# One read of the states moved behind the correction products in six of eight blocks of a gated delta recurrence

## The chip, the cores and the metric

The kernel runs on one core of a Trainium2 chip. The metric is the device time of one execution in microseconds (us). Engines are TensorE (PE in the profile; PEld is its weight load), VectorE (DVE), ScalarE (ACT), GpSimd (POOL) and SyncE (SP).

## The reference

A layer norm feeds two branches, a gated linear attention and a feed-forward part with low-rank experts; their results are added to the input. Nearly all of what matters here is the recurrence of the attention, for 4 sequences of 512 tokens and 16 heads, so 64 states S of 128 x 128:

```python
def step(S, xs):
    q_t, k_t, v_t, a_t, b_t = xs
    Sk = jnp.einsum('bhvk,bhk->bhv', S, k_t)
    S = a_t[..., None] * S - (b_t[..., None] * (Sk - v_t))[..., None] * k_t[:, :, None, :]
    o_t = jnp.einsum('bhvk,bhk->bhv', S, q_t)
    return (S, o_t)
```

Here a_t is a decay for each row of the state, b_t a number for each head, and k_t, q_t, v_t come from projections, a short convolution and a SiLU. After it come a norm over each head, a gate and the output projection.

## The kernel before

Before the recurrence the kernel computes the norm, the feed-forward branch and the projections, and stores keys, queries, values and decays in device memory. Behind it, it projects the outputs. All engines have programs of their own, in an order written out by hand; each engine takes its instructions in that order, and semaphores tie the engines together.

The recurrence goes in 16 chunks of 32 tokens, and each chunk in 8 blocks (m = 0 to 7) of 4 tokens. X holds, for each token, what the state gives to its key and its query. VectorE runs through the four tokens of a block one after the other (`add`, `dec`, `weigh`, `sub`, L1096 to L1119) and ends the block with the block's weighted values (L1156, L1159). Then what the block adds to later blocks has to be taken out of X there. TensorE transposes the weighted values (`corr_transposes`, L1459), ScalarE copies them out of the accumulators (`corr_copy`, L826), TensorE multiplies them with prepared key products (`corrections`, L1471: 16, 32, 16, 64, 16, 32 and 16 matmuls for blocks 0 to 6, by the list `LEVEL`), and VectorE subtracts the result (`level_sub`, L1058) before it goes on with the next block. Block 7 ends with transposes for the next chunk.

Beside this serial part, each chunk but the last reads the states for the next chunk: 16 reads s = 0 to 15, each of four states. `READ_AT` spreads them over the blocks: none in block 0, then two, two, two, three, two, three, two. A read goes through the engines like this:

- ScalarE decays four states (`decay`, L800, four instructions)
- TensorE transposes them (`state_transposes`, L1420)
- ScalarE copies the transposes to SBUF (`state_copy`, L805)
- TensorE multiplies them with the next chunk's keys and queries (`reads_of`, L1432, eight matmul instructions in the trace, into accumulator bank 7)
- ScalarE copies the result into the next chunk's X (`read_copy`, L814). The next read waits for this copy, since bank 7 is used again.

In a block, ScalarE's order is: decay of the first read, in blocks 1, 3, 5 and 6 a copy of keys (`key_copy`, L741), decay of the second, then state copies and read copies in turn with the evacuations of key preparations (`evac`, L752), then the correction copy. TensorE's order is: for each read its state transposes, then an update of the states (`update`, L1446) or a key preparation (`prep`: L1356, L1378 or key transposes L1348), then the read; then the preparations that are left; then the correction transposes; then the corrections. A preparation can wait for VectorE's subtractions, because it writes the same banks. VectorE adds the updates to the states between two blocks (`state_add`, L1064).

SyncE moves keys, values and outputs between device memory and SBUF; GpSimd finishes the outputs of a block.

Of the kernel before, what the change touches and what calls it, by code (L numbers as in the profile page):

```python
# [82 lines left out]

GATE_AT = [[], [0, 1, 2], [3, 4, 5], [6, 7], [8, 9, 10], [11, 12], [13, 14, 15], []]
IN_LAST = [("g0", 1), ("g4", 1)]
BY_ACT = ("g2", "g0", "kt")
A_ITEMS = [x for items in PREP_AT for x in items if x[0] in BY_ACT]
D_ITEMS = [x for items in PREP_AT for x in items if x[0] not in BY_ACT]
K_ITEMS = [x for x in KEYS_AT if x]
# [4 lines left out]
def slot_pairs(s):  # L94

    u, b = divmod(s, 2)
    return 2 * (u % 2) + b, 4 * (u // 2)


def build(nc, x_tm, wqT, wkT, wvT, waT, wgT, woT, small, w_gate, w_up, w_down, a_gate, b_gate,  # L100
# [15 lines left out]
    with ExitStack() as ctx:  # L116
# [184 lines left out]
        def items_of(m, nxt):  # L301
            return [x for x in PREP_AT[m] if nxt or x in IN_LAST]

        def a_item(n, x, nxt):

            return n * NA + (A_FIRST + 1 + [y for y in A_ITEMS if nxt or y in IN_LAST].index(x))

# [290 lines left out]
        def _(act):  # L598
# [192 lines left out]
            def chunk(n, i, c, nxt, nxt2):  # L791
                d = 1 - c

                def decay(s):

                    j, g0 = slot_pairs(s)
                    act.wait_ge(s_updated, n * 16 + s + 1)
                    for gi in range(4):
                        p = 4 * (g0 + gi) + j
                        ins = nc.scalar.mul(S[:, p, :], S[:, p, :], EX[c][:, 6, p:p + 1])  # L800
                    ins.then_inc(s_scaled, 1)

                def state_copy(s):
                    act.wait_ge(tr_psum, n * 16 + s + 1)
                    nc.scalar.copy(STR[:, s % 2].rearrange("k g v -> k (g v)"), bank(6)).then_inc(tr_ready, 1)  # L805

                def read_copy(s):

                    j, g0 = slot_pairs(s)
                    act.wait_ge(rd_psum, n * 16 + s + 1)  # L810
                    if s == 0:
                        act.wait_ge(o_ready, n * NB + 1)
                    dst = X[d].rearrange("v l (g j) e t -> v j g l (e t)", j=4)[:, j, g0:g0 + 4]
                    nc.scalar.copy(dst, bank(7).rearrange("v (g l o x) -> v o g l x", g=4, l=NB, o=2)[:, j % 2]).then_inc(x_read, 1)  # L814

                def corr_copy(m):

                    L = LEVEL[m]
                    for k in range((L + 7) // 8):
                        act.wait_ge(pt_psum, n * N_PT + PT_AT[m] + k + 1)  # L820
                        if L == 32:
                            dst, src = PT32[:, 4 * k:4 * k + 4].rearrange("r g v -> r (g v)"), bank(k)
                        else:
                            w = min(64 * L, 512)
                            dst, src = PTL[:, 512 * k:512 * k + w], bank(2 + k, w)
                        nc.scalar.copy(dst, src).then_inc(pt_ready, 1)  # L826

                for m in range(NB):
                    reads = READ_AT[m] if nxt else []
                    keys = KEYS_AT[m] if nxt or m == 1 else None  # L830
                    evacs = [(x, b) for b, x in enumerate(items_of(m, nxt)) if x[0] in BY_ACT]

                    def next_evac():
                        if evacs:
                            x, b = evacs.pop(0)
                            what, w = x
                            if what == "g0":
                                act.wait_ge(r_stored, n * 128 + 64)
                            evac(what, w, b, a_item(n, x, nxt))

                    if m == 1:
                        act.wait_ge(e_in[c], i * 16 + 16)
                    if reads:
                        decay(reads[0])
                    if keys:
                        act.wait_ge(corr_full, n * 9 + 2 + m)
                        if m == 3:
                            act.wait_ge(kb_in[d], (i + c) * 16 + 16)
                        key_copy(c if m == 1 else d, *keys)
                    for k, s in enumerate(reads):  # L850
                        if k == 0 and len(reads) > 1:
                            decay(reads[1])
                        state_copy(s)
                        if k == 0 and len(reads) > 2:
                            decay(reads[2])
                        if k > 0 and m not in (1, 3):
                            next_evac()
                        read_copy(s)
                    while evacs:
                        next_evac()  # L860
                    if m < NB - 1 or nxt:
                        corr_copy(m)
                    for h in ([] if nxt else GATE_AT[m]):
                        if h == 0:
                            act.wait_ge(o_ready, n * NB)
                        act.wait_ge(gate_psum, h + 1)
                        nc.scalar.copy(GATE[:, h, :], bank(4 + h % 4)).then_inc(gate_raw, 1)
                        if h % 4 == 3:
                            gate_sigmoid(h // 4, h + 1)
# [378 lines left out]
        def _(pe):  # L1248
# [162 lines left out]
            def chunk(n, i, c, nxt, nxt2):  # L1411
# [11 lines left out]
                def reads_of(s):  # L1423
                    j, g0 = slot_pairs(s)
                    pe.wait_ge(tr_ready, n * 16 + s + 1)
                    if s == 0:
                        pe.wait_ge(kq_in[d], (i + 1 + c) * 16)
                    else:
                        pe.wait_ge(x_read, 1 + n * 16 + s)
                    for gi in range(4):  # L1430
                        p0 = 4 * (g0 + gi) + j // 2 * 2
                        ins = mm(bank(7)[:, 128 * gi:128 * (gi + 1)].rearrange("v (l x) -> v l x", l=NB), STR[:, s % 2, gi, :],  # L1432
                                 KQ[d][:, :, p0:p0 + 2].rearrange("k l p e t -> k l (p e t)"), start=True, stop=True)
                    ins.then_inc(rd_psum, 1)
# [54 lines left out]
                def prep_taken(m):  # L1489

                    for x in items_of(m, nxt):
                        if x[0] in BY_ACT:
                            pe.wait_ge(pa_done, a_item(n, x, nxt))
# [8 lines left out]
                for m in range(NB):  # L1502
                    reads = READ_AT[m] if nxt else []
                    preps = list(enumerate(items_of(m, nxt)))
                    if m == 1 or m == 3:
                        preps.reverse()
                    updates = U_AT[m] if nxt else []
                    if not reads:
                        for u in updates:
                            update(u)  # L1510
                    if m == 0 and nxt:
                        keep_awake(3)
                    for k, s in enumerate(reads):
                        state_transposes(s)
                        if k == 0 and updates:
                            update(updates[0])
                        elif preps:
                            prep(m, *preps.pop(0))
                        reads_of(s)
                    for x in preps:  # L1520
                        prep(m, *x)
                    if m == NB - 1:
                        prep_taken(m)
                    if m < NB - 1 or nxt:
                        corr_transposes(m)
                    if m == 3 and nxt:
                        update(4)
                    if m < NB - 1:
                        prep_taken(m)
                        corrections(m)  # L1530
                        for h in ([] if nxt else GATE_AT[m]):
                            if h == 0:
                                pe.wait_ge(ld_last, 16)
                                pe.wait_ge(xnT_in, 16)
                                pe.wait_ge(corr_sub, n * N_SUB + 8)
                            if h >= 4:
                                pe.wait_ge(gate_raw, h - 3)
                            gate(h, 0, 4 + h % 4)
                    elif nxt:
                        pe.wait_ge(x_read, 1 + n * 16 + 16)  # L1540
                        for hf in range(2):
                            pe.wait_ge(pt_ready, n * N_PT + PT_AT[m] + 2 * hf + 2)
                            carried(hf)
# [98 lines left out]
```

## Time and profile before

| | |
|---|---|
| three runs | 2565.31, 2570.42, 2566.15 us; median 2566.15 |
| profiled execution | span 2570.0 us (of the time around the span the page tells nothing) |
| PE busy | 2189.9 us (85%) |
| VectorE busy | 1919.8 us (75%) |
| ScalarE busy | 1284.1 us (50%) |
| GpSimd busy | 578.0 us (22%) |

Busy shares are over the whole span. Matmuls are pipelined and their ends are modelled, so a busy PE is not PE at its peak. The recurrence's chunks take the middle of the span; the time of one chunk there is the distance between the transposes of block 7 in two chunks, some 92 us.

### The profile page before, as it was taken

What the parts mean: (1) busy time and instruction counts of PE and PEld (TensorE: products, weight loads), DVE (VectorE), ACT (ScalarE), POOL (GpSimd) and SP (SyncE); (2) the same over time, 40 slices, a digit from 0 to 9 for tenths busy, and PEclk for the clock granted to TensorE, in tenths of its full rate; (3) what the DMA queues carried; (4) which work ended last, traced back from release to release, by engine and by line L of the source; (5) the groups of instructions that cost most, each with busy time, mean ns of one, the idle gap of its engine ahead of it and who ended that gap; (6) DMA issues with size and microseconds to landing.
All of it is one profiled execution on the core that took longest, in us unless ns stands there. A gap on an engine that the chain in (4) does not pass through costs nothing.

```text
span 2570.0 us, 60812 instructions
## 1 busy us (share of the span) xinstructions
PE 2189.9 (85%) x21482; PEld 1615.4 (63%) x21482; DVE 1919.8 (75%) x4383; ACT 1284.1 (50%) x2748; POOL 578.0 (22%) x577
## 2 busy tenths in 40 slices
PE   7999999999957878878887887887788786799998
PEld 4445888888846667657666666766666664344343
DVE  4222999999968889888888988988888898633324
ACT  3000778777735445445445445544544544335443
POOL 0000354444432222222222222222222222200000
PEclk9999999999968888898889889888988988899999
DMA  6000477766696455555555556555555556310210
GB/s 247 9 8 14 162 265 267 269 252 248 240 333 203 158 185 187 170 192 186 166 193 181 187 173 196 183 172 194 180 187 172 181 186 218 145 66 17 82 69 21
DMA packets 211155, 434.45 MB, mean 169 GB/s; under 512 B 47152, under 2 KB 160552, under 8 KB 181720
## 3 DMA queue, kind: packets, MB, share of 16 engines
q1 hardware_dynamic: 207880, 420.24, 47.2%
q10 hardware_dynamic: 2976, 10.72, 1.1%
q8 instruction: 156, 2.56, 0.4%
q14 instruction: 95, 0.78, 0.1%
q0 software_dynamic: 48, 0.16, 0.0%
HBM read 295.13 MB, written 136.98 MB: 168 GB/s over the span
## 4 chain that ended last, share of the span: by engine, by line
PE 50%; DVE 23%; issue 13%; ACT 12%; DMA 1%; DVEq 1%; ACTq 1%; POOL 0%; POOLq 0%; SPq 0%
PE PS L1432 11%; DVE arena L1013 9%; ACT arena L800 5%; PE PS L1573 4%; PE PS L1378 4%; PE PS L1305 3%; PE PS L1420 3%; PE PS L1407 3%; PE PS L1471 3%; DVE arena L1047 3%; PE PS L1459 3%; DVE arena L1104 2%; PE PS L1328 2%; ACT arena L805 2%; PE PS L1559 2%
## 5 line engine op out<-in xcount | busy, mean ns | idle before, releaser
L1328 PE MATMUL PS<-arena 128*128 x2048 | 463.6, 386 | 1.8 <-DVEq L998 0.9
L1013 DVE SCALAR_TENSOR_TENSOR arena<-PS,SM,arena 128x256 f32<-128x256 f32 x1152 | 452.8, 479 | 15.5 <-ACT arena L670 15.5
L1328 PEld LDWEIGHTS PS<-arena 128*128 128x128 f32 x2048 | 383.4, 188 | 82.1 <-DVE arena L1013 6.5
L1432 PE MATMUL PS<-arena 128*128 128x128 f32 x1920 | 336.3, 329 | 77.1 <-ACT arena L805 76.2
L1432 PEld LDWEIGHTS PS<-arena 128*128 128x128 f32 x1920 | 285.0, 228 | 119.7 <-ACT arena L805 99.3
L578 POOL TENSOR_TENSOR arena<-arena 128x256 f32<-128x256 f32 x128 | 114.6, 896 | 1068.8 <-DVE arena L1119 1068.8
L800 ACT ACTIVATE arena<-arena 128x128 f32<-128x128 f32 x960 | 302.0, 395 | 0.0
L670 ACT ACTIVATE arena<-PS,SM 128x256 f32<-128x256 f32 x384 | 209.5, 564 | 89.3 <-PE PS L1328 84.3
L814 ACT COPY arena<-PS 128x256 f32<-128x256 f32 x240 | 89.5, 373 | 272.0 <-PE PS L1432 271.2
L826 ACT COPY arena<-PS 128x512 f32<-128x512 f32 (+1 forms) x188 | 91.0, 521 | 244.9 <-PE PS L1459 244.6
L1420 PE MATMUL PS<-ident,arena 128*128 128x128 f32 x960 | 180.0, 319 | 23.3 <-ACT arena L800 21.6
L1058 DVE TENSOR_TENSOR arena<-arena,PS 128x512 f32<-128x512 f32 x192 | 127.5, 685 | 85.6 <-PE PS L1471 82.0
L1119 DVE TENSOR_TENSOR arena<-arena 128x384 f32<-128x384 f32 (+2 forms) x384 | 175.3, 457 | 14.0 <-DVE arena L1096 0.9
L1446 PE MATMUL PS<-arena 32*128 32x128 f32 x1920 | 164.6, 318 | 22.6 <-DVE arena L1047 16.5
L546 POOL TENSOR_TENSOR arena<-arena 128x512 f32<-128x512 f32 x64 | 80.3, 1276 | 436.8 <-ACT arena L699 436.8
L1112 DVE TENSOR_TENSOR arena<-arena 128x384 f32<-128x384 f32 (+2 forms) x384 | 173.0, 450 | 6.6
L1096 DVE TENSOR_TENSOR arena<-arena 128x64 f32<-128x64 f32 x512 | 159.5, 311 | 23.5 <-ACTq L783 6.7
L1104 DVE TENSOR_TENSOR arena<-arena 128x384 f32<-128x384 f32 (+2 forms) x384 | 173.9, 453 | 2.2
L1471 PE MATMUL PS<-arena 32*128 32x64 f32 x3072 | 122.5, 294 | 60.2 <-ACT arena L826 60.2
L1226 DVE TENSOR_TENSOR arena<-PS,arena 128x512 f32<-128x512 f32 x64 | 44.2, 691 | 171.8 <-ACT arena L885 171.8
L1446 PEld LDWEIGHTS PS<-arena 32*128 32x128 f32 x1920 | 138.1, 216 | 45.3 <-issue 26.9
L1459 PE MATMUL PS<-ident,arena 128*128 128x128 f32 x624 | 93.8, 281 | 78.4 <-DVE arena L1159 37.3
(134 smaller groups left out, 3598.2 us busy)
## 6 DMA issues: line engine op xcount, KB each, us to landing
arena<-g_d SPq DMA_DIRECT2D x126, 1024.0 KB, 5.1
arena<-vas_d SPq DMA_DIRECT2D x124, 384.0 KB, 3.2
vas_d<-arena SPq DMA_DIRECT2D x32, 1024.0 KB, 11.4
kq_d<-arena SPq DMA_DIRECT2D x8, 4096.0 KB, 11.5
arena<-kq_d SPq DMA_DIRECT2D x14, 2048.0 KB, 8.0
arena<-beta_d SPq DMA_DIRECT2D x8, 2048.0 KB, 9.2
kb_d<-arena SPq DMA_DIRECT2D x8, 2048.0 KB, 10.3
vas_d<-arena SPq DMA_DIRECT2D x8, 2048.0 KB, 12.4
```

What stands on the lines that cost most here:

```text
L670: nc.scalar.activation(ACC[:, x % NACC, h], raw[:, :, HALO:HALO + PT_], ACT.Identity, bias=CB[:, w, hh:hh + 1], scale=CW[:, w, KC - 1, hh: ...
L800: ins = nc.scalar.mul(S[:, p, :], S[:, p, :], EX[c][:, 6, p:p + 1])
L1013: nc.vector.scalar_tensor_tensor(acc, raw[:, :, i:i + PT_], CW[:, w, i, hh:hh + 1], acc, ALU.mult, ALU.add).then_inc(job_free if i == TAPS ...
L1104: tt(xs, xs, A[:, :, t].unsqueeze(2).unsqueeze(3).to_broadcast([128, NP, 2, 3 - t]), ALU.mult).then_inc(x_dec, 1)
L1112: tt(TMP[:, :, 0:6 - 2 * t].rearrange("v p (e t) -> v p e t", e=2), GB[:, m % 2, :, t, :, t + 1:4], W[:, :, t].unsqueeze(2).unsqueeze(3).t ...
L1119: tt(xs, xs, TMP[:, :, 0:6 - 2 * t].rearrange("v p (e t) -> v p e t", e=2), ALU.subtract).then_inc(x_sub, 1)
L1328: ins = mm(dst.rearrange("p (b n) -> p b n", b=B), W4[:, w, kt, DH * h:DH * (h + 1)], XNT[:, kt, :, bass.ds(c * PT_ + (HALO - halo), halo ...
L1420: ins = nc.tensor.transpose(bank(6)[:, 128 * gi:128 * (gi + 1)], S[:, 4 * (g0 + gi) + j, :], ident[:, :])
L1432: ins = mm(bank(7)[:, 128 * gi:128 * (gi + 1)].rearrange("v (l x) -> v l x", l=NB), STR[:, s % 2, gi, :], KQ[d][:, :, p0:p0 + 2].rearrange ...
L1446: ins = mm(bank(4 + b)[:, 128 * gi:128 * (gi + 1)], PT32[rows, g0 + gi, :], KBT[rows, g0 + gi, :], start=True, stop=True)
L1459: ins = nc.tensor.transpose(bank(first + g // 4)[:, 128 * (g % 4):128 * (g % 4 + 1)], P[:, 128 * g:128 * (g + 1)], ident[:, :])
L1471: ins = mm(bank(j)[:, 64 * g:64 * (g + 1)], PTL[rows, 128 * g:128 * (g + 1)], GL[L][rows, 64 * (s * G + g):64 * (s * G + g + 1)], start=Tr ...
```

## The change

The list `READ_LATE` names blocks 1 to 6. In these blocks TensorE no longer issues the block's last read in the loop over the reads (its state transposes stay there), but behind the block's corrections; ScalarE copies that read's result behind the correction copy. Blocks 0 and 7 stay as they are, and so does the last chunk, which has no reads.

```diff
+READ_LATE = [1, 2, 3, 4, 5, 6]
...
 # ScalarE
-                        read_copy(s)
+                        if m not in READ_LATE or s != reads[-1]:
+                            read_copy(s)
                     while evacs:
                         next_evac()
                     if m < NB - 1 or nxt:
                         corr_copy(m)
+                    if m in READ_LATE and reads:
+                        read_copy(reads[-1])
...
 # TensorE
-                        reads_of(s)
+                        if m not in READ_LATE or s != reads[-1]:
+                            reads_of(s)
                     for x in preps:
                         prep(m, *x)
...
                     if m < NB - 1:
                         prep_taken(m)
                         corrections(m)
+                        if m in READ_LATE and reads:
+                            reads_of(reads[-1])
```

## Rows read from the trace of the kernel before

**Rows 1.** The page, chain that ended last: shares of the span by engine.
```profile
PE 50%; DVE 23%; issue 13%; ACT 12%; DMA 1%; DVEq 1%; ACTq 1%; POOL 0%; POOLq 0%; SPq 0%
```

**Rows 2.** The page, costliest groups: count; busy, mean ns; idle before, releaser.
```profile
L814 ACT COPY arena<-PS 128x256 f32<-128x256 f32 x240 | 89.5, 373 | 272.0 <-PE PS L1432 271.2
```

**Rows 3.** Timeline, end of block 1: start us, us, engine, line, count [idle before].
```profile
970.48 1.58 PE L1432 MATMUL PS<-arena 128*128 128x128 f32 x8
...
974.35 1.12 PE L1471 MATMUL PS<-arena 32*128 32x64 f32 x32 [0.68 <-ACT arena L826]
...
974.19 2.44 ACT L800 ACTIVATE arena<-arena 128x128 f32<-128x128 f32 x8
```

**Rows 4.** Timeline, end of block 2, TensorE and ScalarE.
```profile
982.16 0.41 PE L1459 MATMUL PS<-ident,arena 128*128 128x128 f32 x2 [1.25 <-DVE arena L1156]
...
979.98 0.59 ACT L752 COPY arena<-PS 128x512 f32<-128x512 f32 x1 [0.56 <-PE PS L1356]
...
982.61 0.37 ACT L826 COPY arena<-PS 128x256 f32<-128x256 f32 x1 [1.29 <-PE PS L1459]
```

**Rows 5.** Timeline, block 3 and the start of block 4.
```profile
986.79 2.07 PE L1432 MATMUL PS<-arena 128*128 128x128 f32 x8
...
990.66 1.72 PE L1432 MATMUL PS<-arena 128*128 128x128 f32 x8
992.31 1.10 PE L1378 MATMUL PS<-arena 128*32 128x64 f32 x64
...
995.34 1.92 PE L1471 MATMUL PS<-arena 32*128 32x64 f32 x62
...
995.00 2.45 ACT L800 ACTIVATE arena<-arena 128x128 f32<-128x128 f32 x8
```

**Rows 6.** Timeline, end of block 4 and the first decay of block 5.
```profile
1003.15 1.10 PE L1356 MATMUL PS<-arena 128*32 128x64 f32 x64 [2.68 <-DVE arena L1058]
...
1006.45 1.16 PE L1432 MATMUL PS<-arena 128*128 128x128 f32 x8 [0.68 <-ACT arena L805]
1007.44 0.38 PE L1459 MATMUL PS<-ident,arena 128*128 128x128 f32 x2
1008.34 0.67 PE L1471 MATMUL PS<-arena 32*128 32x64 f32 x16 [0.52 <-ACT arena L826]
...
1005.81 0.58 ACT L805 COPY arena<-PS 128x512 f32<-128x512 f32 x1
...
1007.91 0.38 ACT L826 COPY arena<-PS 128x256 f32<-128x256 f32 x1
1008.17 1.28 ACT L800 ACTIVATE arena<-arena 128x128 f32<-128x128 f32 x4
```

**Rows 7.** Timeline, end of block 6.
```profile
1027.19 0.60 PE L1348 MATMUL PS<-ident,arena 128*128 128x128 f32 x4
...
1027.83 0.58 ACT L752 COPY arena<-PS 128x512 f32<-128x512 f32 x1 [2.40 <-PE PS L1348]
1028.31 0.38 ACT L814 COPY arena<-PS 128x256 f32<-128x256 f32 x1
1028.58 0.60 ACT L805 COPY arena<-PS 128x512 f32<-128x512 f32 x1
...
1030.69 0.38 ACT L826 COPY arena<-PS 128x256 f32<-128x256 f32 x1
```

**Rows 8.** Timeline, end of block 7.
```profile
1037.66 0.59 ACT L752 COPY arena<-PS 128x512 f32<-128x512 f32 x1
...
1038.38 1.96 PE L1459 MATMUL PS<-ident,arena 128*128 128x128 f32 x16 [1.03 <-ACT arena L752]
```

**Rows 9.** Stretches: length, busy us (instructions) of five engines, granted clock, DMA.
```profile
985.50:991.50 6.00, 5.89 (x60) 5.09 (x59) 5.69 (x16) 2.20 (x6) 0.01 (x1) 0.50 0.58 187
1012.50:1015.50 3.00, 3.00 (x40) 2.67 (x42) 2.45 (x9) 0.96 (x2) 0.56 (x1) 0.50 0.56 224
1016.00:1037.00 21.00, 15.69 (x241) 13.53 (x230) 18.16 (x40) 13.60 (x36) 4.02 (x5) 1.00 0.52 170
```

## The prediction

> **What bounds the kernel now.** I read the chain that ended last first, then the group of the read copies, then the timeline of one chunk (958 to 1041 us) block by block. By engine the chain is half TensorE, a quarter VectorE, an eighth ScalarE [rows 1]: in the recurrence these three hand one thing round, and no engine is full. The group of the read copies [rows 2] shows two things: 240 of them, so 16 reads in each of 15 chunks (the last chunk has none), and 271.2 us in which ScalarE stood idle in front of a read copy until TensorE's read was done, 1.13 us each. So ScalarE does not run ahead of the reads; decay, state transposes, state copy, read, read copy are one alternating chain of the two engines, and I call it the read chain.
>
> The timeline says which wait ends last in a block. Correction transposes wait for VectorE in block 2 (1.25 us idle) [rows 4], and in block 4 the key preparation ahead of the second read does (2.68 us) [rows 6]. There the read chain has slack. In blocks 1, 3, 5 and 6 the correction transposes stand directly behind TensorE's reads and preparations, and in block 7 they wait 1.03 us for a ScalarE evacuation that itself comes straight behind the last read copy [rows 8]. So a chunk ends when the read chain ends, and the slack of blocks 2 and 4 is all that it has.
>
> **The change, part by part.** Per block 1 to 6 one read (8 matmul instructions, 1.16 us at full clock [rows 6]) and one read copy (0.27 us until ScalarE's next instruction [rows 7]) go from before the correction transposes to behind the correction products. Nothing is added or removed, no DMA moves, no queue of SyncE or GpSimd is passed. The preparations were ahead of the correction transposes already: the loop that empties them stands before, so that half of the title costs nothing. The state transposes and the state copy of that last read stay where they are.
>
> What it takes off: the correction transposes start earlier, by about 1 us for the read and by what the read waited for.
>
> What it adds is a wait in ScalarE's queue. The read copy now stands behind the correction copy and waits for the products and the read; behind it in the queue stand the decays of the next block's reads, and TensorE's next state transposes wait for these. Before, the decays started right behind the correction copy and lay beside the products. That ScalarE does not overtake shows in block 6: the read copy of 1028.31 belongs to a read that TensorE issues ahead of the key transposes of 1027.19, and still it stood behind the evacuation that waited 2.40 us for these transposes [rows 7].
>
> The price of one block is: end of the products, plus a read of 1.16, plus 0.27 for its copy, less the time at which the decays started.
> - Products of 32 (blocks 1, 5): 974.35 + 1.12 + 1.43 = 976.90, against 974.19: 2.71 us [rows 3].
> - Products of 16 (blocks 2, 4, 6): 1008.34 + 0.67 + 1.43 = 1010.44, against 1008.17: 2.27 us [rows 6].
> - Products of 64 (block 3): 995.34 + 1.92 + 1.43 = 998.69, against 995.00: 3.69 us [rows 5].
>
> Now the ledger of a chunk: how much later than before (+) the correction copy of a block starts, and from it the first decay of the next.
> - Block 1 starts as before. The read of 1.58 us leaves [rows 3]; I keep 0.28 back, as TensorE starts the next instruction before a read's end and the products behind it now begin sooner, in a stretch of low clock. Copy -1.30, next decay -1.30 + 2.71 = +1.41.
> - Block 2: the evacuation in front of the correction copy comes 1.41 later, 981.39, and the copy 0.59 after it, 981.98 instead of 982.61 [rows 4]: -0.63. VectorE is 1.30 earlier too, so its slack no longer stops the transposes. Next decay -0.63 + 2.27 = +1.64.
> - Block 3: the read leaves at low clock, 992.31 - 990.66 = 1.65 [rows 5]. Copy 0.0, next decay +3.68.
> - Block 4 has the slack: the first transposes stood behind the products until 997.26, though the decay (half of a pair of 2.45 us from 995.00) was done by 996.3 [rows 5], about 1.0; then the 2.68 us of idle [rows 6]. Together 3.68: the delay is just used up. At the end the copy needs only the last state copy (1005.81 + 0.58 = 1006.39) instead of 1007.91 [rows 6]: -1.5. Next decay +0.8.
> - Block 5: read 0.99 (1007.44 - 1006.45) and copy 0.27 leave [rows 6, 7]: -0.5. Next decay +2.2.
> - Block 6: from the key transposes to the correction copy 3.50 us (1027.19 to 1030.69); without the last read it is 0.64 to the evacuation, 0.48 to the read copy, 0.27 to the state copy, 0.48 to the correction copy, 1.87 [rows 7]. Credit 1.63, copy +0.6. Next decay +2.9.
> - Block 7 is not changed and has no slack: evacuation 1037.66, transposes 1038.38 behind it [rows 8]. All 2.9 us stay.
>
> So prices of 15.9 us a chunk stand against credits and slack of 13.0. Over 15 chunks: 15 x 2.9 = 43 us. The first block and everything outside the recurrence keep their time. Against the profiled execution, of which the page gives a span of 2570.0 us and nothing around it (0.15% over the median of the runs, 2566.15, and inside their spread), this is 2613; against the median 2609 us.
>
> What the ledger cannot read from rows is where TensorE's clock falls after the change. In this chunk it was granted 0.50 (1.2 GHz) from 985.5 to 991.5, after TensorE had waited 1.25 us before the transposes of block 2 [rows 4] and again for the copy behind them; from 1012.5 to 1015.5, in block 5, it was 0.50 too, and 1.00 (2.4 GHz) from 1016 to 1037 [rows 9]. At the low level the two reads of block 3 took 2.07 and 1.72 us [rows 5] instead of 1.16: 0.91 + 0.56 = 1.47 us for such a stretch. The ledger keeps these stretches where they are. Bounds: if those of blocks 3 and 5 vanish, some 2.4 us a chunk come back (1.47, and 0.91 for one read in block 5); if two are added, 2 x 1.47 = 2.9 more. I take zero between the two. The change puts more quiet time in front of each first read (read copy, two decays, state copy: only transposes and one update in it) but fills the time after the products, so neither end is nearer.
>
> **Rivals.**
> A. The late decays are hidden and the earlier corrections win. Place: the end of block 4, where the correction copy comes 1.5 us sooner. If all that follows had room for the delay, that 1.5 us would stay: 15 x -1.5 = -23, 2543 us. It decides at block 7: the delay of 2.9 must be under what the transposes of block 7 have as slack against the read chain. For it: TensorE waits for VectorE twice in a chunk [rows 4, 6]. Against: in block 7 it is the evacuation behind the last read copy that releases them [rows 8].
> B. The low-clock stretches of blocks 3 and 5 vanish: 2.9 - 2.4 = 0.5 us a chunk, 7.5 us, 2574. At its edge this is no change. For it: the idle time in front of the transposes of block 2 goes. Against: about 3.3 us between one block's last read and the next block's first in blocks 2 and 4, one key copy (about 1 us) more in 3, 5 and 6.
> C. Two more low stretches a chunk: 43 + 15 x 2.94 = 87, 2653 us. For it: that quiet time, six times a chunk instead of the two or three places now. Against: a stretch that falls where TensorE waits anyway costs nothing.
> On C the Trainium skill has a rule, in TensorE: Matmul & The Clock Gate, Part 1, "What's actually happening": for a model of a kernel the penalty of ramping up the clock is under 1% of a typical span. By it the whole cost of the low clock, before or after, would stay under 26 us, and C would end near 2630. The trace goes against it: the two reads of block 3 alone pay 1.47 us, 22 us over 15 chunks, and block 3 is not the only place, so I leave C as it is.
> D. The change does nothing. The order on both engines does change in each of the 15 chunks, so only a lag that is fully absorbed would look so; that is the edge of B.
>
> **How the numbers follow.** Forecast 0.58, A 0.10, B 0.12, C 0.20. The likeliest is the ledger, 2609 us. Its own errors are some 1 us a chunk, 15 us either way (2594 to 2624). The range goes on to B and most of C: 2570 to 2652; A and the ends of B and C stay out. The smallest change that a measurement here tells from none is 0.2%, 5 us. Faster by more than that: A, 0.10. Within it: the edge of B, 0.06. Slower: 0.84.
>
> **What would show it.** Right: in blocks 1 to 6 the correction transposes follow the preparations (blocks 1, 3, 5) or the last state transposes (4) without a read between; the first decay of blocks 2 to 7 starts 2.3 to 3.7 us after the point where the correction copy let it start before; the wait of the 240 read copies for TensorE grows well over 271 us, since 90 of them now wait for products and read; the 2.68 us of idle in block 4 is gone; a chunk is some 2.9 us longer, and block 7 starts its transposes that much later while VectorE's part of a block keeps its length. Wrong: if block 7's transposes come to wait for VectorE, or if a chunk shortens, the read chain was not the bound and A holds. If the chunk grows by 5 us or more with the same order of instructions and more stretches granted 0.50, C holds; if the stretch of block 3 is at 1.00, B.

## The result, and the profile after

The changed kernel takes 2710.34 us (median of 4 runs, 2702.92 to 2714.11), against 2566.26 us for the kernel before (2565.31 to 2570.42): ratio 1.0543, 95% interval 1.0525 to 1.0561, so 5.4% slower. The 144.1 us are 9.6 us for each of the 15 chunks that have reads. The forecast was 2609 us, in a range of 2570 to 2652: the sign was right, the size less than a third of what came, and the time lies outside the range.

The page of the kernel after, in its order: granted clock in 40 slices, the chain that ended last by engine, and three groups (count; busy us, mean ns; idle before, releaser):

```profile
PEclk9999999999867778788778788777778877899999
...
PE 59%; DVE 17%; ACT 11%; issue 10%; DMA 1%; ACTq 1%; DVEq 1%; POOL 0%; POOLq 0%; SPq 0%
...
L1436 PE MATMUL PS<-arena 128*128 128x128 f32 x1920 | 358.1, 343 | 24.2 <-ACT arena L806 24.1
...
L1424 PE MATMUL PS<-ident,arena 128*128 128x128 f32 x960 | 209.0, 358 | 150.2 <-ACT arena L801 149.8
...
L815 ACT COPY arena<-PS 128x256 f32<-128x256 f32 x240 | 89.5, 373 | 430.3 <-PE PS L1436 430.1
```

Two things have changed at once. The waits of the read chain are longer: the read copies wait 430.1 us for TensorE where it was 271.2 [rows 2], and the state transposes now wait 149.8 us for the decays; in the kernel before the page has that group as:

```profile
L1420 PE MATMUL PS<-ident,arena 128*128 128x128 f32 x960 | 180.0, 319 | 23.3 <-ACT arena L800 21.6
```

And TensorE itself is slower with the same instructions: a state transpose takes 358 ns in the mean instead of 319, the granted clock of the whole execution is 0.869 instead of 0.908, and TensorE's share of the chain grew from 50% [rows 1] to 59%. The kernel before has this row of slices:

```profile
PEclk9999999999968888898889889888988988899999
```

A chunk, from VectorE's end of one block 0 to that of the next, took 91.7 to 92.6 us before in 12 of the last 14 chunks. After it takes 102.2 to 102.8 in 9 of them, and in two as little as 95.7, with the same instructions. Stretches of the kernel after: a long chunk, a short one, and five places in the long one (length; busy us and instructions of TensorE, its weight loads, VectorE, ScalarE, GpSimd; granted clock, DMA share, GB/s):

```profile
1080.10:1182.50 102.40, 79.88 (x1146) 69.43 (x1147) 78.35 (x184) 47.09 (x120) 19.64 (x25) 0.77 0.50 164
1182.50:1278.20 95.70, 73.74 (x1155) 60.87 (x1153) 78.39 (x184) 46.86 (x120) 21.71 (x25) 0.89 0.53 175
1095.00:1101.00 6.00, 6.00 (x44) 5.11 (x47) 5.79 (x16) 2.06 (x7) 1.82 (x3) 0.50 0.38 98
1109.00:1115.00 6.00, 5.83 (x109) 5.34 (x110) 3.94 (x8) 1.20 (x4) 2.31 (x3) 0.50 0.77 235
1122.00:1128.00 6.00, 6.00 (x67) 5.21 (x69) 5.86 (x16) 3.32 (x10) 1.60 (x2) 0.50 0.65 212
1146.00:1152.00 6.00, 6.00 (x55) 5.12 (x57) 4.20 (x13) 4.24 (x12) 1.57 (x2) 0.50 0.21 66
1160.00:1166.00 6.00, 5.78 (x26) 5.33 (x26) 3.40 (x11) 3.32 (x9) 2.31 (x3) 0.50 0.21 56
```

The same for the chunk of the kernel before on which the forecast rests, and for its longest stretch at low clock, in blocks 0 and 1:

```profile
957.00:1048.70 91.70, 73.28 (x1151) 61.02 (x1151) 79.24 (x183) 47.01 (x120) 22.21 (x24) 0.87 0.53 176
961.20:971.30 10.10, 9.56 (x86) 7.93 (x87) 9.70 (x24) 5.20 (x13) 3.72 (x6) 0.50 0.48 157
```

VectorE and ScalarE are busy for the same time, within about 1%, in all three chunks. TensorE is not. A mean of 0.77 between the levels 0.50 (1.2 GHz) and 1.00 (2.4 GHz) means 2 x 0.23 x 102.4 = 47 us at the low level; before it was 2 x 0.13 x 91.7 = 24, in the short chunk 2 x 0.11 x 95.7 = 21. The last five stretches lie in blocks 2, 3, 4, 6 and 7; before, such stretches lay in blocks 0 and 1 (the longest, 10.1 us), in 3 and in 5, and from 1016 to 1037 us, into block 7, the clock was at 1.00 [rows 9].

What the order itself did is best seen at the end of block 6. Timeline of the kernel after, TensorE, then ScalarE (start us, us, instruction, count, idle before):

```profile
1156.83 0.67 PE L1475 MATMUL PS<-arena 32*128 32x64 f32 x16 [1.50 <-ACT arena L827]
1157.43 1.16 PE L1436 MATMUL PS<-arena 128*128 128x128 f32 x8
1160.22 1.12 PE L1424 MATMUL PS<-ident,arena 128*128 128x128 f32 x4 [1.64 <-ACT arena L801]
1161.13 1.06 PE L1352 MATMUL PS<-ident,arena 128*128 128x128 f32 x4
1162.02 2.07 PE L1436 MATMUL PS<-arena 128*128 128x128 f32 x8
...
1165.62 1.53 PE L1436 MATMUL PS<-arena 128*128 128x128 f32 x8
...
1168.17 1.97 PE L1463 MATMUL PS<-ident,arena 128*128 128x128 f32 x16 [1.02 <-ACT arena L753]
...
1156.37 0.40 ACT L827 COPY arena<-PS 128x256 f32<-128x256 f32 x1
1158.62 0.37 ACT L815 COPY arena<-PS 128x256 f32<-128x256 f32 x1 [1.85 <-PE PS L1436]
1158.89 2.45 ACT L801 ACTIVATE arena<-arena 128x128 f32<-128x128 f32 x8
```

The read of 1157.43 now stands behind the products of 1156.83, its copy waits 1.85 us for it, and the decays start at 1158.89, 2.52 us behind the correction copy of 1156.37; in block 4 of the kernel before they stood 0.26 behind it [rows 6]. TensorE waits 1.64 us for the first of them, as it does (1.63 or 1.64 us) in each of blocks 2 to 6 of this chunk, and then runs most of block 7 at half clock (0.50 from 1160 to 1166): its reads take 2.07 and 1.53 us instead of 1.16.

### The profile page after: what moved, and what is told of

It reads as the page before. It is cut to its first block, busy times and chain, and to the rows that moved or that the text cites. A ratio compares the mean times of both kernels' runs of the same rounds, so it can differ in the third digit from the quotient of the medians.

```text
span 2701.2 us, 60812 instructions
## 1 busy us (share of the span) xinstructions
PE 2288.2 (85%) x21482; PEld 1711.6 (63%) x21482; DVE 1906.4 (71%) x4383; ACT 1285.0 (48%) x2748; POOL 545.3 (20%) x577
## 4 chain that ended last, share of the span: by engine, by line
PE 59%; DVE 17%; ACT 11%; issue 10%; DMA 1%; ACTq 1%; DVEq 1%; POOL 0%; POOLq 0%; SPq 0%
PE PS L1436 12%; DVE arena L1017 9%; PE PS L1424 6%; ACT arena L801 5%; PE PS L1450 5%; PE PS L1475 4%; PE PS L1580 4%; PE PS L1382 4%; PE PS L1309 3%; PE PS L1411 3%; DVE arena L1051 2%; PE PS L1463 2%; PE PS L1332 2%; PE PS L1566 2%; PE PS L1575 2%
## 5 line engine op out<-in xcount | busy, mean ns | idle before, releaser
L1332 PEld LDWEIGHTS PS<-arena 128*128 128x128 f32 x2048 | 383.4, 188 | 82.1 <-DVE arena L1017 6.5
L1436 PE MATMUL PS<-arena 128*128 128x128 f32 x1920 | 358.1, 343 | 24.2 <-ACT arena L806 24.1
L1436 PEld LDWEIGHTS PS<-arena 128*128 128x128 f32 x1920 | 303.7, 241 | 58.7 <-ACT arena L806 34.1
L1424 PE MATMUL PS<-ident,arena 128*128 128x128 f32 x960 | 209.0, 358 | 150.2 <-ACT arena L801 149.8
L815 ACT COPY arena<-PS 128x256 f32<-128x256 f32 x240 | 89.5, 373 | 430.3 <-PE PS L1436 430.1
L1424 PEld LDWEIGHTS PS<-ident,arena 128*128 128x128 f32 x960 | 153.6, 185 | 169.8 <-ACT arena L801 169.8
L1450 PE MATMUL PS<-arena 32*128 32x128 f32 x1920 | 189.9, 353 | 26.6 <-DVE arena L1051 26.6
L1100 DVE TENSOR_TENSOR arena<-arena 128x64 f32<-128x64 f32 x512 | 150.9, 295 | 75.1 <-ACT arena L815 56.9
L1450 PEld LDWEIGHTS PS<-arena 32*128 32x128 f32 x1920 | 161.0, 248 | 53.3 <-DVE arena L1051 28.7
L1475 PEld LDWEIGHTS PS<-arena 32*128 32x128 f32 x3072 | 104.4, 198 | 100.3 <-ACT arena L827 81.4
```

What stands on the lines that cost most here:

```text
L1100: tt(W[:, :, t], V[:, :, t], W[:, :, t], ALU.add).then_inc(v_add, 1)
L1332: ins = mm(dst.rearrange("p (b n) -> p b n", b=B), W4[:, w, kt, DH * h:DH * (h + 1)], XNT[:, kt, :, bass.ds(c * PT_ + (HALO - halo), halo ...
L1424: ins = nc.tensor.transpose(bank(6)[:, 128 * gi:128 * (gi + 1)], S[:, 4 * (g0 + gi) + j, :], ident[:, :])
L1450: ins = mm(bank(4 + b)[:, 128 * gi:128 * (gi + 1)], PT32[rows, g0 + gi, :], KBT[rows, g0 + gi, :], start=True, stop=True)
L1475: ins = mm(bank(j)[:, 64 * g:64 * (g + 1)], PTL[rows, 128 * g:128 * (g + 1)], GL[L][rows, 64 * (s * G + g):64 * (s * G + g + 1)], start=Tr ...
```

## Experiments

Two theories went in. The first: the order costs what the ledger of the prediction says, 2.9 us a chunk, and the rest of the 9.6 is TensorE at 1.2 GHz in stretches that the quiet time in front of each first read brings. The second: the order alone costs all 9.6 us, by a chain that the ledger did not see, and the low clock is only the mark of a TensorE that waits longer. Most of the edits use a helper of products that nobody reads; one of them is two matmul instructions in the trace, 0.94 us at full clock (1.88 for two in the timeline of e1_fill). Both kernels have three like them in block 0 already, by `keep_awake(3)`.

```
def fill(b, count):
    for _ in range(count):
        mm(bank(b), ident[:, :], PT32[:, 0:4].rearrange("r g v -> r (g v)"), start=True, stop=True)
```

### e1_fill: two such products behind each late read

```
 reads_of(reads[-1])        # the late read, blocks 1 to 6
+fill(6, 2)
```

> The changed kernel with two extra 128x512 products of no use (into the bank of the state transposes) behind each late read, where TensorE waits for the read copy and the decays. Theory 1 (the order costs the ledger's 2.9 us a chunk, the rest of the 144 us is TensorE at 1.2 GHz in stretches that the change brings): most stretches go back to a granted clock of 1.00 and the time falls to 2590 to 2640 us. Theory 2 (the order alone costs 9.6 us a chunk, the low clock is only a sign of the idle engine and falls on waits): 2700 to 2720 us, whatever the clock does.

Measured: 2569.58 us (10 runs), ratio to before 1.0006, 0.9995 to 1.0017; mean clock 0.934. Work was added, nothing was reordered, and 140.8 us went. The second theory expected 2700 to 2720 and falls; the first (2590 to 2640) expected too little to come back, as the products also took away low clock that the kernel before has. Stretch of one chunk of this kernel (columns as above):

```profile
1415.80:1507.60 91.80, 76.11 (x1170) 60.63 (x1171) 79.21 (x184) 46.84 (x120) 23.11 (x25) 0.91 0.54 183
```

At the low level it spends 2 x 0.09 x 91.8 = 17 us, where the chunk of the kernel before has 24. In this chunk TensorE keeps its full clock from block 2 to the transposes of block 7; in most others of this kernel a short stretch at low clock lies in blocks 6 and 7. Its timeline at the end of block 6, TensorE, then ScalarE:

```profile
1483.74 0.67 PE L1475 MATMUL PS<-arena 32*128 32x64 f32 x16 [1.50 <-ACT arena L827]
1484.34 1.16 PE L1436 MATMUL PS<-arena 128*128 128x128 f32 x8
1485.34 1.88 PE L1509 MATMUL PS<-arena,ident 128*128 128x512 f32 x4
1487.13 0.66 PE L1424 MATMUL PS<-ident,arena 128*128 128x128 f32 x4
...
1488.78 1.16 PE L1436 MATMUL PS<-arena 128*128 128x128 f32 x8 [0.55 <-ACT arena L806]
...
1493.23 1.96 PE L1463 MATMUL PS<-ident,arena 128*128 128x128 f32 x16 [1.03 <-ACT arena L753]
...
1483.28 0.41 ACT L827 COPY arena<-PS 128x256 f32<-128x256 f32 x1
1485.54 0.37 ACT L815 COPY arena<-PS 128x256 f32<-128x256 f32 x1 [1.85 <-PE PS L1436]
1485.81 2.45 ACT L801 ACTIVATE arena<-arena 128x128 f32<-128x128 f32 x8
```

The added products (1485.34) fill just the time in which TensorE waits for the decay, the order and, at this place, ScalarE's wait of 1.85 us are those of the kernel after, and the reads of block 7 run at full clock. From correction copy to the transposes of block 7 it is 1493.23 - 1483.28 = 9.95 us. Before it was 1038.38 - 1030.69 = 7.69 [rows 7, 8], after 1168.17 - 1156.37 = 11.80. So the order costs 2.26 us here (the prediction priced it at 2.27), the clock 1.85 on top.

### e5_fill_one: one product instead of two

```
+fill(6, 1)
```

> The changed kernel with one extra 128x512 product behind each late read instead of two. If the excess is the stretches granted 1.2 GHz, the time falls with the count of them: between the 2570 us of two products and the 2710 us of none, 2580 to 2660 us, with a mean granted clock between 0.869 and 0.934. If the extra products helped in another way (as a delay, say), one would give about half or all of it with the clock unchanged at 0.87.

Measured: 2578.08 us (10 runs), ratio 1.0028, 1.0016 to 1.0041; clock 0.930. One product gives back 132 of the 141 us. That is 2 us under the range for a time that falls with the count of products (2580 to 2660); the clock rose, so the products did not help as a delay alone.

### e9_fill_2_4: two products, only behind the late reads of blocks 2 and 4

```
+fill(6, (2 if m in (2, 4) else 0))
```

> The changed kernel with two extra 128x512 products behind the late reads of blocks 2 and 4 alone. Late reads in 2 and 4 alone had cost 71 us, in 5 and 6 alone 69 us. If each quiet place brings its own low stretches, this takes back about half of what products behind all six did (141 us): 2625 to 2655 us. If one place starts the clock's fall and the rest follows from it: 2575 to 2600 (it was here) or 2690 to 2710 us (it was not).

Measured: 2660.29 us (2642.72 to 2672.96), ratio 1.0349, 1.0291 to 1.0406; clock 0.894. 50 us come back, a third of 141, for two of six places: 5 us outside the range for half of it, and neither all nor nothing. It is not one of these two quiet places alone that starts the low clock for a whole chunk.

### e2_fill_more: further products, behind the updates and in block 0

```
+FILL_U = [0, 1, 1, 1, 1, 1, 1, 0]
-keep_awake(3)
+keep_awake(6)
+pe.wait_ge(x_read, 1 + n * 16 + s); fill(7, FILL_U[m])   # behind the first update
+fill(6, 2)                                               # as in e1_fill
```

> As the one before, and also one such product between the update and the first read of blocks 1 to 6, and six instead of three in block 0. Theory 1: nearly no stretch below 1.00 in the recurrence, blocks 0 and 1 gain too, 2560 to 2620 us. Theory 2: 2700 to 2730 us, since TensorE has more to do.

Measured: 2586.99 us (2585.62 to 2591.72), ratio 1.0079, 1.0062 to 1.0096; clock 0.955. The clock rose and the time rose with it, by 17 us over e1_fill. State transposes and first read of block 2, in e1_fill and then in this kernel:

```profile
1431.91 0.66 PE L1424 MATMUL PS<-ident,arena 128*128 128x128 f32 x4
1433.58 1.16 PE L1436 MATMUL PS<-arena 128*128 128x128 f32 x8
...
1441.99 0.66 PE L1425 MATMUL PS<-ident,arena 128*128 128x128 f32 x4
1444.63 1.05 PE L1437 MATMUL PS<-arena 128*128 128x128 f32 x8
```

Where TensorE did not wait, the product stands in the way: the read starts 2.64 us behind the transposes instead of 1.67. In block 3, where e1_fill's read waited 0.84 us for the state copy, it is 2.64 against 2.59.

### e3_hoist: the next block's first decay ahead of the late read copy

```
-if reads:
+if reads and m - 1 not in READ_LATE:
     decay(reads[0])
 ...
 corr_copy(m)
 if m in READ_LATE and reads:
+    decay(READ_AT[m + 1][0])
     read_copy(reads[-1])   # the late one
```

> The changed kernel, but ScalarE does the first decay of the next block ahead of the late read copy, so that it lies beside the correction products again. If the price of the order is the decay that stands behind the read copy (the ledger): most of 2.3 to 3.7 us a block goes, a chunk is at or below that of the kernel before, 2530 to 2590 us. If the price is the read copy's wait itself, or the read that keeps TensorE from the next transposes: 2660 to 2710 us.

Measured: 2534.30 us (2527.2 to 2542.3), ratio 0.9861, 0.9833 to 0.9888; clock 0.924. This is faster than both kernels. Its timeline at the end of block 6, TensorE, then ScalarE:

```profile
1198.95 0.67 PE L1476 MATMUL PS<-arena 32*128 32x64 f32 x16 [1.50 <-ACT arena L827]
1199.55 1.16 PE L1437 MATMUL PS<-arena 128*128 128x128 f32 x8
1200.55 0.60 PE L1425 MATMUL PS<-ident,arena 128*128 128x128 f32 x4
...
1198.49 0.41 ACT L827 COPY arena<-PS 128x256 f32<-128x256 f32 x1
1198.75 1.30 ACT L801 ACTIVATE arena<-arena 128x128 f32<-128x128 f32 x4
1200.75 0.37 ACT L815 COPY arena<-PS 128x256 f32<-128x256 f32 x1 [0.69 <-PE PS L1437]
```

The decay starts 0.26 us behind the correction copy as it did before, lies beside products and read, and the state transposes follow the read without a wait. Against e1_fill, whose clock was no lower, the kernel is 35.3 us faster, 2.35 us a chunk. Hoisting does two things in one: it takes the decay out from behind the wait, and it takes away the quiet time, so the clock recovers (0.869 to 0.924) with no added work. This run alone does not part them; e1_fill, which changes the clock without the order, does.

### e8_hoist_fill and e10_hoist_fill_b0: the hoist with a few products

```
 (e8: e3_hoist and)
+FILL_U = [0, 0, 0, 1, 0, 2, 2, 0]
+pe.wait_ge(x_read, 1 + n * 16 + s); fill(7, FILL_U[m])   # behind the first update
 (e10: e8 and)
-keep_awake(3)
+keep_awake(4)
```

> The version with the first decay ahead of the late read copy (2534 us), with extra 128x512 products between update and first read, one in block 3 and two in blocks 5 and 6. If its low stretches of blocks 5 and 6 cost time: they go and 10 to 25 us with them, 2505 to 2525 us. If they fall on waits: 2530 to 2545 us.

> The version with the first decay ahead of the late read copy and extra products in blocks 3, 5 and 6 (2516 us), with four instead of three products that are there for the clock in block 0. If the low stretches of blocks 0 and 1 go with it: 1 to 2 us a chunk, 2490 to 2505 us. If the product only delays block 0 where it runs at the low clock: 2515 to 2530 us.

Measured: e8 2516.31 us (2516.19 to 2519.4), ratio 0.9784, 0.9768 to 0.9801, clock 0.937; e10 2526.95 us, ratio 0.9840, 0.9817 to 0.9863, clock 0.942. Both lie in a range that was named: e8 in that for low stretches that cost time, e10 in that for a product that only delays block 0. e8 is the fastest version, 7.2% under the changed kernel and 2.2% under the one before. One product more in block 0 raises the clock a little and costs 10.6 us. One chunk of e8:

```profile
1036.40:1124.00 87.60, 70.45 (x1158) 58.43 (x1159) 78.64 (x183) 46.96 (x120) 23.12 (x25) 0.92 0.57 192
```

### e6_late_5_6 and e7_late_2_4: the move in two blocks alone

```
-READ_LATE = [1, 2, 3, 4, 5, 6]
+READ_LATE = [5, 6]             # e6; e7 has [2, 4]
```

> Late reads in blocks 5 and 6 alone, behind which there is no slack. By the ledger at the clock of the kernel before: block 5 -1.26 + 2.71, block 6 -1.63 + 2.27, together +2.1 us a chunk, 2598 us; with low stretches that follow the new quiet places, up to 2640. If only the clock counts and the order costs nothing: 2560 to 2575 us as long as the mean granted clock stays near 0.908.

> Late reads in blocks 2 and 4 alone, the two with slack. By the ledger: block 2 gains nothing (its transposes wait for VectorE anyway) and block 3 and 4 start 2.27 late, which the slack of block 4 takes; block 4 -1.5 + 2.27, so +0.8 us a chunk in the end, 2578 us (2570 to 2590). If each late block costs alike: a third of 144 us, 2610 us.

Measured: e6 2639.83 us (2636.67 to 2644.39), ratio 1.0270, 1.0253 to 1.0288, clock 0.886; e7 2641.57 us (2633.58 to 2655.82), ratio 1.0278, 1.0238 to 1.0318, clock 0.895. By order alone the ledger gave 2598 and 2578, so both are too slow for it, and in both the clock fell. e6 stands at the end of its range with low stretches (2640); e7 misses both of its readings (2570 to 2590, and 2610). One reason for e7 is in its trace, TensorE in block 4:

```profile
1784.45 1.10 PE L1360 MATMUL PS<-arena 128*32 128x64 f32 x64 [2.68 <-DVE arena L1062]
```

The idle time that was to take up the delay of block 2 is still there in full, 2.64 to 2.71 us in each of the 15 chunks. It is a wait for VectorE's subtraction, and with block 3 in its old place the delay goes through block 3's corrections to VectorE as well, so both sides of the wait come later. Without that slack the ledger for e7 is 2.27 + 0.8 = 3.0 us a chunk, not 0.8. +69 and +71 make 140, nearly the 144 of all six; that the moves in blocks 1 and 3 are free does not follow, since the low stretches need not add up block by block.

### e4_before_fill and e11_before_fill_u: products in the order of before

```
-READ_LATE = [1, 2, 3, 4, 5, 6]
+READ_LATE = []
+FILL_U = [0, 1, 0, 1, 0, 1, 1, 0]      # e4; e11 has [0, 0, 0, 1, 0, 1, 1, 0]
+FILL_CT = [0, 0, 2, 0, 0, 0, 0, 0]     # e4 alone: ahead of the transposes of block 2
-keep_awake(3)                          # e4 alone
+keep_awake(6)
```

> The kernel before (no late reads) with such extra products where its clock falls: one between update and first read in blocks 1, 3, 5, 6, two ahead of the correction transposes of block 2, six instead of three in block 0. Theory 1: the low stretches of blocks 1, 3 and 5 go and 2 to 4 us a chunk come back, 2500 to 2540 us. Theory 2: 2560 to 2580 us.

> The kernel before with one extra product between update and first read in blocks 3, 5 and 6 and nothing else. The earlier attempt on the kernel before, which had them in block 1, before block 2's transposes and in block 0 too, was 12 us slower. If those other places did the harm and the low stretches of blocks 3 and 5 cost what their rows say: 2525 to 2560 us. If the order before leaves no room for such products: 2570 to 2590 us.

Measured: e4 2579.72 us (2575.46 to 2591.96), ratio 1.0045, 1.0029 to 1.0061, clock 0.925; e11 2588.11 us (2574.99 to 2598.41, 10 runs), ratio 1.0064, 1.0041 to 1.0087, clock 0.905. The order of before does not gain from such products, it loses a little: the gain that the first theory expected (2500 to 2540, then 2525 to 2560) did not come, and both times lie in the other range that was named (2560 to 2580, 2570 to 2590). In e4 the clock rose without a gain; whether its low stretches fell on waits or the products cost as much as they gave is not parted. In e11 the clock did not rise (0.905, the kernel before 0.908). So what e1_fill shows for the changed order does not carry over to the order of before. Two neighbouring chunks of e11, with the same order of instructions:

```profile
959.50:1049.50 90.00, 73.31 (x1156) 59.72 (x1156) 78.71 (x183) 46.81 (x120) 23.21 (x25) 0.91 0.55 186
1049.50:1148.60 99.10, 81.29 (x1152) 67.72 (x1153) 78.79 (x183) 47.20 (x120) 21.63 (x25) 0.78 0.50 170
```

They differ by 9.1 us, and by 2 x 0.22 x 99.1 - 2 x 0.09 x 90.0 = 43.6 - 16.2 = 27.4 us at the low level: 0.33 us of chunk for each microsecond at half clock. The long and the short chunk of the kernel after give (102.4 - 95.7) / (47.1 - 21.1) = 0.26. The third estimate is e1_fill itself, with the order of the kernel after: its profiled execution (span 2574.3 us, clock 0.934) is 126.9 us shorter than that of the kernel after (2701.2, 0.869), and has 2 x 0.131 x 2701.2 - 2 x 0.066 x 2574.3 = 368 us less at the low level: 0.35. This is the price that the prediction lacked.

## Why the prediction was right in sign and wrong in size

**The read chain as the bound: right.** Its waits grew as named, block 7 was still released by the evacuation and not by VectorE, and VectorE's busy time in a chunk did not change.

**The price of a block: right.** 2.27 us was said for a block with products of 16, 2.26 was measured at full clock. Rival A, in which the delay is hidden by block 7, falls on the same rows: block 7 has no slack, 1.02 us of wait for the same evacuation as before.

**The credits and the slack: right, as far as the clock lets it be seen.** Start of the correction products after those of block 0, compared with the kernel before, in us (block 7: its transposes); the first row is the prediction's own, the second is that with the stretches of blocks 3 and 5 taken off, 1.47 and 0.91, as rival B prices them:

```
block                          1      2      3      4      5      6      7
forecast                     -1.3   -0.6    0.0   -1.5   -0.5   +0.6   +2.9
forecast, rival B's clock    -1.3   -0.6   -1.5   -3.0   -2.9   -1.8   +0.5
e1_fill, chunk of 1415.8     -1.1   -0.7   -1.0   -2.5   -3.1   -2.2    0.0
e1_fill, chunk of 1323.6     -1.1   -0.7   -2.0   -3.3   -3.9   -3.0   +0.5
after, chunk of 1080.1       -2.3   +1.3   +2.7   +4.3   +3.7   +6.8  +10.9
```

In the first chunk of e1_fill the second row holds within about half a microsecond in every block. In the second, whose pattern most chunks of e1_fill have, blocks 3 to 6 come 0.3 to 1.2 us earlier than that row and a low stretch in blocks 6 and 7 takes this back; so the credits there are up to a microsecond larger than forecast, and that the end agrees is in part the clock's doing. The 2.68 us of idle in block 4 are gone in the kernel after, and were used up as said: the preparation (1127.12) starts directly behind the state transposes. Timeline of block 4 after, TensorE:

```profile
1126.13 1.06 PE L1424 MATMUL PS<-ident,arena 128*128 128x128 f32 x4
1127.12 1.91 PE L1360 MATMUL PS<-arena 128*32 128x64 f32 x64
1128.96 1.16 PE L1436 MATMUL PS<-arena 128*128 128x128 f32 x8
1129.95 0.60 PE L1424 MATMUL PS<-ident,arena 128*128 128x128 f32 x4
1130.39 0.38 PE L1463 MATMUL PS<-ident,arena 128*128 128x128 f32 x2
1131.51 0.67 PE L1475 MATMUL PS<-arena 32*128 32x64 f32 x16 [0.73 <-ACT arena L827]
```

**The clock: wrong, and this is the step that failed.** "What the ledger cannot read from rows is where TensorE's clock falls after the change", it said, and took zero between -2.4 and +2.9 us a chunk. The profiled execution of the kernel after spends 2 x 0.131 x 2701.2 = 708 us at 1.2 GHz, that of the kernel before 2 x 0.092 x 2570.0 = 473: 235 us more. At 0.26 to 0.35 us for each that is, as an estimate, 61 to 82 of the 131 us between the two spans, so 4 to 5.5 us a chunk where the prediction had nothing. The rest, 49 to 70 us or 3.3 to 4.7 a chunk, is the order, which was forecast at 43 us or 2.9. The same sum leaves 2.6 to 3.4 us a chunk for the order in e1_fill (133 us less at low clock than before, 4.3 us longer), 1.4 to 2.1 in e6 (ledger 2.1) and 2.8 to 3.3 in e7 (ledger 0.8 as forecast, 3.0 without the slack). The bound of two more stretches a chunk was too low: the long chunk has them in blocks 2, 3, 4, 6 and 7, each about twice as long as that of block 5 before. In block 4 the products of the preparation (1127.12) show it, 1.91 us where they took 1.10 [rows 6]. The longest stretch of the chunk before, in blocks 0 and 1, does not stand in the prediction's list.

The reason given for zero failed as well: "but fills the time after the products". The read behind the products does fill TensorE for 1 us, but what follows is a stretch in which ScalarE does the read copy and the decays and TensorE waits (1.63 or 1.64 us in each of blocks 2 to 7 of the long chunk). Rival C named this quiet time, "six times a chunk instead of the two or three places now", with the right mechanism and 44 us for what came to 61 to 82; it got a chance of 0.20, and its 2653 us lay just outside the range. By the prediction's own sign (a chunk longer by 5 us or more, more stretches at 0.50) it is C that holds. It should have been asked of each of the six places what a low stretch there costs on the read chain: six times 1.47 would have given 2609 + 132 = 2741 as the far end.

The Trainium skill's rule that was weighed there (TensorE: Matmul & The Clock Gate, Part 1, "What's actually happening") puts the penalty of ramping up at under 1% of a typical span. Read as a bound on all that the low clock costs, as the prediction read it, it does not hold in this kernel: of two kernels with the same order, the one with added products, e1_fill, is 140.8 us faster, 5.2% of 2710. Here the clock does not rise once but falls again several times in each chunk.

**What stays open.** Why the kernel before repeats a favourable pattern in 12 of its last 14 chunks while its order with products added (e4, e11) scatters from 88.3 to 99.2 us a chunk, and why the kernel after has chunks of 95.7 and of 102.4, is not settled; neither is which idle time brings on which stretch. The move in blocks 1 and 3 alone was not tried, and the clock could not be held fixed while the order was changed, so the 1.4 to 4.7 us a chunk of the order rest on executions compared at unequal clocks and on one price for all low stretches, wherever they lie, except in block 7.

## What to carry to other kernels

An instruction put behind a wait in an in-order queue delays all that stands behind it: its price is the end of the new wait less the time at which the next instruction started before, and it is often saved by putting that next, independent instruction ahead of the wait (here 35 us against e1_fill; with what the clock gave back, the change turned from 5.4% slower to 1.4% faster). Idle time counts as slack only while what it waits for stays where it is: in e7 the awaited subtraction came later too, and the 2.68 us took up nothing. Where TensorE alternates with another engine and its clock already falls in places, a sum of durations at a fixed clock is only part of a forecast: price each new quiet place as a possible stretch at half clock, on the path, and let the range hold all of them. A few useless products in a quiet place are a cheap test of this, and a cure only where TensorE really waits; judge it by the time, not by the mean clock.

## What the runs showed of the hardware that was not expected

- Added work made a kernel 5% faster: 132 us with one unread product at 90 places, 141 us with two (e5_fill_one, e1_fill).
- A higher mean clock is not a shorter time: 0.955 took 2587 us (e2_fill_more), 0.934 took 2570 (e1_fill), 0.924 took 2534 (e3_hoist).
- In one execution the same order of instructions takes 90.0 or 99.1 us a chunk (e11), 95.7 or 102.4 (after), and the difference goes with the time at half clock. Slower TensorE work also leaves the other engines' time as it was: VectorE was busy 78.4 us in both chunks of the kernel after.
